# Conditional attention: q and k projected pair by pair inside the attention loop

## What was changed

The stage ahead of the attention projects only pairs 0 and 1. The q and k of pair P+2 are projected in the two steps of pair P: k in the even one, q in the odd one, in the PSUM bank of the value products, and split and stored beside the attention's own work. The operands of both batches of a pair are loaded together, in packets of 1 KB, into a ring of two slots, asked for when the exponentials of the pair before the current one are done. The rows of the maxima move from 96 to 64, so fewer rows are set to zero. ScalarE, not SyncE, issues the stores of the maxima, and the values are computed from the same tile of x as the projections. The attention is written out for all batches where before most of them ran in a hardware loop. The core of the diff:

```diff
-ROW_MAX = 96
+ROW_MAX = 64
 ROWS = ROW_MAX + PARTS
+ROW_MAX_A = 96
+ROWS_A = ROW_MAX_A + PARTS
...
+        q_op = weights_region.carve([128, 2, H, 2 * T], BF16)
+        k_op = weights_region.carve([128, 2, H, 2 * T], BF16)
+        v_b = weights_region.carve([128, 2, KC, H, 32])
+        neg_max = weights_region.carve([128, 2, KC, H])
...
+            def store_q(pair):
+                for p in range(PARTS):
+                    if p == 1:
+                        sp.wait_ge(q_second, pair + 1)
+                    if p == 2:
+                        sp.wait_ge(q_third, pair + 1)
+                    sp.dma_start(q_parts[pair:pair + 1, :, p, :, :].rearrange("a h d t -> (a h) d t"),
+                                 q_split[:, p, :]).then_inc(q_out, 16)
+
+            def store_k(pair):
+                for p in range(PARTS):
+                    if p == 1:
+                        sp.wait_ge(k_second, pair + 1)
+                    if p == 2:
+                        sp.wait_ge(k_third, pair + 1)
+                    at = PARTS - 1 - p
+                    sp.dma_start(k_parts[pair:pair + 1, :, at, :, :].rearrange("a h d t -> (a h) d t"),
+                                 k_split[:, p, :]).then_inc(k_out, 16)
+
+            def load_q(pair):
+                k = pair % 2
+                if pair >= 2:
+                    sp.wait_ge(exp_done, 8 * (2 * pair - 2))
+                if pair == 1:
+                    sp.wait_ge(set_step, 4)
+                sp.wait_ge(q_out, 16 * PARTS * (pair + 1))
+                load_runs(q_op, q_parts, pair, k)
+
+            def load_k(pair):
+                k = pair % 2
+                if pair >= 2:
+                    sp.wait_ge(exp_done, 8 * (2 * pair - 2))
+                if pair == 1:
+                    sp.wait_ge(rows_set, 2)
+                sp.wait_ge(k_out, 16 * PARTS * (pair + 1))
+                load_runs(k_op, k_parts, pair, k)
+                sp.dma_start(k_op[ROW_BIAS:ROW_BIAS + PARTS, k, :, :],
+                             bias_parts[pair:pair + 1, :, :, :].rearrange("a p b t -> (a p) (b t)").unsqueeze(1).broadcast_to([PARTS, H, 2 * T])
+                             ).then_inc(op_in[k], 16)
+
+            def load_runs(op, parts, pair, k):
+                row = 0
+                for n in RUNS:
+                    first = 0 if op is q_op else PARTS - n
+                    sp.dma_start(op[row:row + n * DC, k, :, :],
+                                 parts[pair:pair + 1, :, first:first + n, :, :].rearrange("a h p d t -> (a p d) h t")).then_inc(op_in[k], 16)
+                    row += n * DC
...
+            sp.wait_ge(q_first, 1)
+            store_q(0)
+            sp.wait_ge(k_first, 1)
+            store_k(0)
             sp.wait_ge(bias_step, 8)
-            sp.dma_start(bias_parts, bias_split[:, :, :]).then_inc(bias_out, 16)
...
+            for p in range(PARTS):
+                sp.dma_start(bias_parts[:, p, :, :], bias_split[:, p, :]).then_inc(bias_out, 16)
             sp.wait_ge(rows_set, 1)
-            sp.wait_ge(set_step, 2)
-
-            def load_operands(b, r):
-                pair, half, slot = b // 2, b % 2, r % RING
-                for op, parts in ((q_op, q_parts), (k_op, k_parts)):
-                    row = 0
-                    for n in RUNS:
-                        first = 0 if op is q_op else PARTS - n
-                        src = parts[bass.ds(pair, 1), :, first:first + n, :, bass.ds(half * T, T)]
-                        sp.dma_start(op[row:row + n * DC, slot, :, :],
-                                     src.rearrange("a h p d t -> (a p d) h t")).then_inc(op_in[slot], 16)
-                        row += n * DC
-                bias = bias_parts[bass.ds(b, 1), :, :].rearrange("a p t -> (a p) t").unsqueeze(1)
-                sp.dma_start(k_op[ROW_BIAS:ROW_BIAS + PARTS, slot, :, :],
-                             bias.broadcast_to([PARTS, H, T])).then_inc(op_in[slot], 16)
-                sp.dma_start(x_b[:, slot, :],
-                             x[bass.ds(b, 1), :, :].rearrange("a c t -> (a c) t")).then_inc(op_in[slot], 16)
-
-            load_operands(0, 0)
-            load_operands(1, 1)
-
-            def store_max(b, r, half):
-                sp.wait_ge(third_done, 2 * b + half + 1)
-                for p in range(PARTS):
-                    sp.dma_start(q_op[ROW_MAX + p:ROW_MAX + p + 1, r % RING, half * HALF:(half + 1) * HALF, :],
-                                 max_split[:, half, p, :]).then_inc(max_in[half], 16)
-
-            def step(b, r):
-                if there(b):
-                    store_max(b, r, 1)
-                    if there(b + 2):
-                        if there(b - 1):
-                            sp.wait_ge(exp_done, b * 8)
-                        load_operands(b + 2, r + 2)
-                if there(b + 1):
-                    store_max(b + 1, r + 1, 0)
-
-            attention_steps(sp, step)
+            sp.wait_ge(set_step, 1)
+            load_q(0)
+            sp.wait_ge(bias_out, 16 * PARTS)
+            load_k(0)
+            load_x(2)
+            load_mask(2)
+            sp.wait_ge(k_first, 2)
+            store_k(1)
+            sp.wait_ge(q_first, 2)
+            store_q(1)
+
+            def step(b):
+                if b < 0:
+                    return
+                pair = b // 2
+                if b % 2 == 0:
+                    if pair + 1 < PAIRS:
+                        load_q(pair + 1)
+                        load_k(pair + 1)
+                    if pair + 2 < PAIRS:
+                        sp.wait_ge(k_first, pair + 3)
+                        store_k(pair + 2)
+                else:
+                    if pair + 3 < PAIRS:
+                        load_x(pair + 3)
+                        load_mask(pair + 3)
+                    if pair + 2 < PAIRS:
+                        sp.wait_ge(q_first, pair + 3)
+                        store_q(pair + 2)
...
+            def project(pair, w, bank):
+                pe.wait_ge(x_in[pair % 3], 16 * (pair // 3) + 16)
+                xs = x_pair[:, pair % 3, :, :].rearrange("c b t -> c (b t)")
+                mm = pe.matmul(ps[:, bank, :], w[:, :], xs, start=True, stop=True)
+                mm.then_inc(q_ready if w is wq_t else k_ready, 1)
+
+            project(0, wq_t, 0)
+            project(0, wk_t, 1)
+            project(1, wk_t, 2)
+            project(1, wq_t, 3)
+            pe.wait_ge(q_rest_done, 2)
+            pe.wait_ge(k_masked_done, 2)
+
+            def project_ahead(b):
+
+                if there(b - 1):
+                    pe.wait_ge(pv_copied, 4 * b)
+                project(b // 2 + 2, wq_t if b % 2 else wk_t, PV)
...
+                    if now and u == 1 and b // 2 + 2 < PAIRS:
+                        project_ahead(b)
...
+            def split_q(pair, bank, part):
+                if part == 0:
+                    act.wait_ge(q_ready, pair + 1)
+                    if pair:
+                        act.wait_ge(q_out, 16 * PARTS * pair)
+                    act.activation(q_split[:, 0, :], ps[:, bank, :], ACT.Copy, scale=DC ** -0.5).then_inc(q_first, 1)
+                else:
+                    act.wait_ge(q_rest_done, pair + 1)
+                    act.activation(q_split[:, 1, :], q_rest[:, :], ACT.Copy).then_inc(q_second, 1)
+
+            def split_k(pair, part):
+                if part == 0:
                     act.wait_ge(k_masked_done, pair + 1)
-                    act.activation(k_split[:, k, 0, :], k_masked[:, k, :], ACT.Copy).then_inc(k_first, 1)
-                    act.wait_ge(q_rest_done, pair + 1)
-                    act.activation(q_split[:, k, 1, :], q_rest[:, k, :], ACT.Copy).then_inc(q_second, 1)
+                    if pair:
+                        act.wait_ge(k_out, 16 * PARTS * pair)
+                    act.activation(k_split[:, 0, :], k_masked[:, :], ACT.Copy).then_inc(k_first, 1)
+                else:
                     act.wait_ge(k_rest_done, pair + 1)
-                    act.activation(k_split[:, k, 1, :], k_rest[:, k, :], ACT.Copy).then_inc(k_second, 1)
-
-            rounds(act, PAIRS // 2, split)
+                    act.activation(k_split[:, 1, :], k_rest[:, :], ACT.Copy).then_inc(k_second, 1)
+
+            split_q(0, 0, 0)
+            split_k(0, 0)
+            split_q(0, 0, 1)
+            split_k(0, 1)
+            split_k(1, 0)
+            split_k(1, 1)
+            split_q(1, 3, 0)
+            split_q(1, 3, 1)
...
+            def store_max(b, half):
+                act.wait_ge(third_done, 2 * b + half + 1)
+                for p in range(PARTS):
+                    act.dma_start(q_op[ROW_MAX + p:ROW_MAX + p + 1, b // 2 % 2, half * HALF:(half + 1) * HALF, b % 2 * T:(b % 2 + 1) * T],
+                                  max_split[:, half, p, :]).then_inc(max_in[half], 16)
...
+                    if now and u == 2:
+                        store_max(b, 1)
...
+                    if ahead and u == 6:
+                        store_max(b + 1, 0)
...
```

(141 more changed lines are left out.)

175 lines of the change are left out of this document (67 added, 108 removed).

## The computation

```python
def _L0_cond_ref(x, mask, Wq, Wk, Wv, b):        # x: 16 x 128 x 256
    def proj(W):
        y = jnp.einsum('oc,bct->bto', W, x)
        return y.reshape(B, T, H, Dh).transpose(0, 2, 1, 3)
    Q, K, V = (proj(Wq), proj(Wk), proj(Wv))
    att = jnp.einsum('bhqd,bhkd->bhqk', Q, K) * (1.0 / math.sqrt(Dh))
    att = att + b[0]
    m = mask[:, None, None, :]
    att = att * m + (1.0 - m) * NEG_INF
    att = jax.nn.softmax(att, axis=-1)
    y = jnp.einsum('bhqk,bhkd->bhqd', att, V)
...
x = x + _L0_attn_ref(_L0_cond_ref(x, cond_2048, ...), ...)
x = x + _L0_ffn_ref(_L0_cond2_ref(x, cond_2048, ...), ...)
```

## Baseline

| what | before |
|---|---|
| median of 3 runs | 1241.11 us (1234.79 to 1246.18) |
| the profiled execution | 1240.54 us, span 1238.7 us |
| busy in the whole span | PE 866.7, DVE 596.3, ACT 476.5, POOL 362.0 us |
| busy from 60 to 80 us | PE 0.00, DVE 11.68, ACT 2.43, POOL 6.78 us |
| busy from 180 to 220 us | PE 34.31, DVE 28.30, ACT 26.41, POOL 2.51 us |
| one batch of the attention, by the maxima's third part (L1706) at 194.50 and 212.36 us | 17.9 us |
| the copies of the projection stage on ACT (L1100 to L1106), its operations on DVE (L1332, L1334) | 0.60 to 0.63 us, 0.67 to 0.69 us each |
| the zeroing of 6144 words per row in k_op (L1309) | 5.18 us |
| granted clock from 60 to 80 and from 180 to 220 us | 0.50 and 1.00 |
| share of the DMA engines in the same | 0.70 and 0.53 |

### Profiler output for the unedited kernel

How to read it: one execution, slowest core, us unless ns; L and a number is a source line. 1 busy time by engine, 2 the same in 40 slices (tenths; PEclk the granted TensorE clock), 3 DMA queues, 4 the chain that set the end, 5 groups by cost and what they waited for, 6 DMA issues and landing times.

```text
span 1238.7 us, 21107 instructions
## 1 busy us (share of the span) xinstructions
PE 866.7 (70%) x5255; PEld 534.3 (43%) x5256; DVE 596.3 (48%) x1572; ACT 476.5 (38%) x996; POOL 362.0 (29%) x378
## 2 busy tenths in 40 slices
PE   2418888788887306999879688872578778778810
PEld 1104544454453102333246456561456666656600
DVE  5256666676672423444226564552444344333446
ACT  2404656565564001344314232221245445445510
POOL 7510000000003420111103433445245455445410
PEclk8657989999999756999969787876799899899955
DMA  3772544553522886677412222222344444445477
GB/s 97 200 112 33 64 52 45 62 56 46 54 33 87 326 317 135 144 160 164 112 48 70 88 79 79 99 85 87 101 134 144 132 146 141 135 133 150 151 271 285
DMA packets 148833, 150.32 MB, mean 121 GB/s; under 512 B 58153, under 2 KB 134354, under 8 KB 148082
## 3 DMA queue, kind: packets, MB, share of 16 engines
q1 hardware_dynamic: 132706, 113.62, 39.3%
q0 software_dynamic: 12240, 33.83, 7.6%
q10 hardware_dynamic: 3840, 2.30, 0.6%
HBM read 98.22 MB, written 59.53 MB: 127 GB/s over the span
## 4 chain that ended last, share of the span: by engine, by line
PE 42%; issue 26%; DMA 8%; DVE 5%; another core or an unknown queue 5%; POOL 5%; SPq 4%; ACT 3%; ACTq 0%; POOLq 0%; DVEq 0%
PE ps L1063 7%; PE ps L1081 6%; PE ps L833 5%; PE ps L1070 3%; DMA step_region<-base_d 3%; DMA weights_region<-in_x 2%; PE ps L1076 2%; PE ps L995 2%; PE ps L967 2%; PE ps L939 2%; PE ps L908 1%; SPq L435 1%; PE ps L802 1%; PE ps L927 1%
## 5 line engine op out<-in xcount | busy, mean ns | idle before, releaser
L1774 POOL DMA_INDIRECT y_tok<-step_region x159 | 153.0, 962 | 163.2 <-DVE step_region L1657 65.1
L1346 DVE TENSOR_REDUCE weights_region<-ps 128x2 f32<-128x512 f32 x256 | 162.9, 683 | 58.1 <-PE ps L667 57.5
L1649 DVE COPY step_region<-ps 128x256 f32<-128x256 f32 x159 | 67.4, 424 | 175.4 <-PE ps L1070 137.5
L1132 ACT ACTIVATE weights_region<-ps 128x1024 f32<-128x1024 f32 x128 | 128.9, 1023 | 38.5 <-PE ps L707 37.3
L667 PE MATMUL ps<-weights_region 96*128 96x256 bf16 x512 | 93.3, 293 | 65.6 <-DMA weights_region<-in_x 50.9
L1761 POOL DMA_INDIRECT xs_d<-step_region x96 | 92.8, 967 | 157.5 <-DVE step_region L1546 130.7
L1063 PE MATMUL ps<-weights_region,step_region 128*128 x636 | 111.7, 301 | 16.5 <-issue 15.2
L1063 PEld LDWEIGHTS ps<-weights_region,step_region 128*128 128x128 f32 x636 | 93.6, 203 | 49.9 <-issue 43.0
L1081 PE MATMUL ps<-weights_region,step_region 128*128 x318 | 104.9, 414 | 4.5 <-ACT step_region L1288 2.9
L1706 POOL TENSOR_TENSOR weights_region<-weights_region 8x256 bf16<-8x256 f32 x32 | 20.1, 627 | 287.6 <-ACT weights_region L1118 287.6
L1293 ACT ACTIVATE step_region<-ps,step_region 128x256 f32<-128x256 f32 x159 | 75.2, 473 | 35.3 <-PE ps L1081 18.7
(11 more groups left out here) (225 smaller groups left out, 1450.3 us busy)
## 6 DMA issues: line engine op xcount, KB each, us to landing
step_region<-xs_d SPq DMA_DIRECT2D x159, 132.0 KB
step_region<-y_tok SPq DMA_DIRECT2D x16, 768.0 KB
xs_d<-in_zeros SPq DMA_DIRECT2D x4, 2112.0 KB, 13.4
weights_region<-in_w SPq DMA_DIRECT2D x4, 2048.0 KB, 8.4
weights_region<-in_w SPq DMA_DIRECT2D x16, 512.0 KB, 4.0
step_region<-x_d SPq DMA_DIRECT2D x16, 256.0 KB
q_parts<-weights_region SPq DMA_DIRECT2D x24, 128.0 KB, 2.5
k_parts<-weights_region SPq DMA_DIRECT2D x24, 128.0 KB, 2.4
```

What stands on the lines that cost most here:

```text
L1132: act.activation(probs[:, u % 4, :, :, :].rearrange("p h c t -> p h (c t)"), ps[:, 2 + 2 * (u % 2):4 + 2 * (u % 2), :], ACT.Exp).then_inc( ...
L1346: dve.tensor_reduce(neg_max[:, r % RING, :, h], ps[:, h % 2, :].rearrange("p (c t) -> p c t", c=KC), AX.X, ALU.max, negate=True).then_inc( ...
L1774: pool.indirect_dma_start(y_tok, bass.IndirectOffsetOnAxis(ap=store_to[:, k:k + 1], axis=0), y_sb[:, k, :], None).then_inc(d_out[k], 16)
```

## Measured

Slower: a run takes 5.1% more time than it did.

The changed kernel takes 1312.93 us in the median of ten runs (1293.94 to 1593.96) against 1238.37 us (1234.79 to 1248.1) for the kernel before; the ratio is 1.0507, with a 95% interval from 1.0448 to 1.0566. The profiled execution takes 1301.33 us.

A forecast was written before the change was run, and what follows sets the result against it. Stages run one after another, so the first two count in full; in the attention TensorE is busiest but waits for operands. 42 and 25 us less, 13 and 16 more, 38 less: 1203 us, range 1183 to 1226 us.

The forecast's parts named there:

- The earlier start: Ahead of the attention: mask of pair 0 at about 25 us, first score at about 44 us, 42 us earlier than before.
- Operand waits: TensorE in the attention: fewer, larger packets should take away most of 24.8 us of waits; counted as 25 us less.
- ScalarE's six stores per batch: Stores of maxima moved to ACT, which stands still 0.61 us for each; exposed rest 1 us per batch, 16 us more.
- The way to a slower kernel: Bursts and copies on ACT, 4.9 us per batch, exposed in full, 79 us over sixteen batches, ending at 1266 us.
- The projections: In the attention, each of twelve batches gains one projection of 1.1 us on TensorE, 13 us more in all.

## Review

### Why the prediction was wrong

The forecast was 1203 us, from 42 us for the earlier start and 25 us of operand waits saved, less 13 us for the projections on TensorE and 16 us for ScalarE. The kernel took 1312.93 us, and the ratio to the one before is 1.0507.

The main cause of the measured outcome is the traffic of transfers that was moved. A pair's operands are loaded in one go at the start of an even step, and the stores of the row maxima, which TensorE needs some 9 us into the step, were handed to ScalarE to be issued 6 us into it, behind that load. They waited until that load was nearly through (stores issued at 124.63 us had no packet moved before 133 us, while 862 packets of SyncE's queue passed): TensorE waited 74.2 us at the transposed scores, up to 11 us at a time, where before it waited 0.7 us. With both undone (loads per batch, the maxima issued by SyncE ahead of them) the ratio falls from 1.0507 to 1.0014; with the rows of the maxima at 96 it falls from 1.0299 to 0.9835. That is 4.9 and 4.6 points, about 60 us. This includes the low clock that followed the waits. With the loads of pairs 2 to 7 left out the attention took 307.8 us instead of 401.6 us.

The second cause is the clock. The change also moved the maxima from rows 96 to 98 to rows 64 to 66, so the two largest groups of matmuls use 64 and 67 rows instead of 96 and 99. In these traces the clock fell after TensorE had stood idle, to the lower of its two levels, 0.50 of full speed (1.2 GHz). With 96 and 99 rows it was back some 4 to 8 us after TensorE had gone on, in all 17 cases of three kernels; with 64 and 67 rows it took 12 to 76 us in 9 of 15 cases of three kernels, up to 39 us in the changed one. With the rows alone put back the kernel took 1276.81 us (ratio 1.0299 instead of 1.0507), and with both moves of transfers undone already the ratio fell from 1.0014 to 0.9835: 2.1 and 1.8 points, 22 to 26 us. In the attention alone the rows gave 40.6 and 25.3 us; the zeroing of the added rows took 4 to 5 us again ahead of it. Fewer rows saved no time per matmul: at the full clock four of them take 0.60 us with 96 rows and 0.60 to 0.61 us with 64.

Point by point:

- **The earlier start** was the right mechanism and mis-sized: 30.8 us came instead of 42 us. The mask of pair 0 was done when foretold (25.08 us), but the load of the first pair was asked for at 33.73 us, where the forecast of 44 us less 15 us puts it at 29 us, and it took 21.5 us from issue to the first score, not the 15 us taken from the two batches of before: x, the mask and the stores of pair 1 were issued into it, 2.67 MB in that stretch.
- **Operand waits** of TensorE: "larger packets should take away most of the 24.8 us". The waits did go in the changed kernel, but not by way of the packets, and a wait three times as long came in their place. Packets of 1 KB took twice as long as those of 512 bytes: the share of the engines times the stretch times 16, over the packets, is 0.790 x 19.6 x 16 / 1790 = 138 ns after and 0.731 x 11.8 x 16 / 1867 = 74 ns before, over all packets of SyncE's queue in the stretch. The pair's load ran for some 19 us as one block, where two of 12 us had stood a step apart. With loads per batch, the maxima stored by SyncE and 96 and 99 rows, TensorE's waits for transfers were 25.5 us in all, as before the change.
- **ScalarE's six stores per batch**: this is the step that failed. The 16 us were put down to the time in which ScalarE stands still for an issue, and the wait of TensorE until the stores land was put at nothing without a reason; it came to 74.2 us. ScalarE's own time was not what held the steps up: with the loads left out and its work unchanged, a step took 17.2 us, against 17.9 us before the change. What was missing is the question what else is in the DMA engines when a small transfer is issued that somebody waits for.
- **The way to a slower kernel** that was named, ScalarE exposed in full at 1266 us, was not the one that came true.
- **The projections** were priced at 13 us, and less came. With only them, the early start, the written-out loop and the shared tile of x left of the change, the attention takes 306.7 us against 301.3 us, 5.4 us more with the same 25.5 us of waits for transfers, and the whole kernel 1218.99 us, a ratio of 0.9835. What the projections cost by themselves was not run.
- **The clock** was left out of the sum, although the rows change was in the diff. The Trainium skill, TensorE: Matmul & The Clock Gate, section "HAM oscillation — how this bites in real kernels", describes a kernel in which the waits between bursts of matmuls bring the clock down again and again. The traces agree with that: the clock fell in each of the changed kernel's waits of some 10 us, after one of 3.3 us where the gap had been filled with matmuls, and after one of 1.76 us in the kernel before. The section "What's actually happening" of the same page of the Trainium skill says that activity releases the throttle; with both moves of transfers undone and 64 and 67 rows in use TensorE was busy for 36.00 of 36 us and the clock stood at 0.50 throughout, and here the measurement decides.

How the rows act on the clock inside the chip is not shown; only that the number of rows, with the zeroing of the added ones ahead of the first score, was the one thing changed in two pairs of kernels. The split between the larger loads and the move of the stores stays open too: each undone alone gave 1264 to 1299 us and 1275 to 1303 us, with the rows at 64.

### What to carry to other kernels

For every small transfer that an engine waits for, list what is in the DMA engines when it is issued; here another engine's queue was no way past a large load. A transfer made larger is a longer block as well, and has to fit between two such small ones. A gap of 2 to 3 us on TensorE cost much more than itself through the clock in the kernels with 64 and 67 rows, so an edit that makes matmuls use fewer rows should be timed by itself even when it looks like tidying.

### What the runs showed of the hardware

- Small stores on ScalarE's queue, issued 6 us after a large load on SyncE's, had no packet moved in 8.4 us, while 862 others went through; only after that did packets of both go through side by side.
- Packets of 1 KB took 138 ns and those of 512 bytes 74 ns in this strided load, so their size brought nothing.
- With 64 and 67 rows in use the clock stayed at 0.50 for 36 us with TensorE busy throughout; with 96 and 99 rows, at the same place of the otherwise same kernel, it stood at 1.00 from 120 us on, some 7 us after TensorE had gone on at 113.04 us. Over three kernels each, it came back within 8 us in 17 of 17 cases with 96 and 99 rows and in 6 of 15 with 64 and 67.
- A wait of 1.76 us, ended at 135.79 us in the kernel before, was followed from 137 us on by a clock of 0.50 for some 3 us.
- Filling a gap of 10 us with matmuls down to 3.3 us did not keep the clock from falling (0.50 from 140 to 161 us), and it saved no time (a ratio of 1.0534 against 1.0507).
